# First stage: four tap matmuls for half of a causal convolution, or one matmul, four scaled copies and three sums

## The diff under test

The first half is now projected like the second, by one matmul. ScalarE reads it from PSUM four times and writes four copies to SBUF, each multiplied by one tap per channel and shifted by 0 to 3 steps. GpSimd adds the four copies with three sums, and ScalarE takes silu of the result from SBUF. The tap weights and their load go. ScalarE's list has the copies of the next batch ahead of the gates of this one, the sigmoid of the routing scores stands before the first silu, and `convolve` waits for the gate of its own half alone (`u1_ready`). `scaled` and `conv0` have two buffers.

```diff
@@ tensors
-    taps = sb("taps", [P, TAPS, P])
-    W_tap = sb("W_tap", [P, TAPS, P])
-    tap_columns = sb("tap_columns", [P, TAPS])
+    tap_columns = sb("tap_columns", [P, HALVES, TAPS])
+    scaled = sb("scaled", [P, 2, TAPS, SEQ])
+    conv0 = sb("conv0", [P, 2, SEQ])
@@ sync
-        sp.dma_start(taps[:], D["taps"]).then_inc(win_in, 16)
@@ gpsimd
+        nc.gpsimd.memset(scaled[:, :, 0:PAD, 0:PAD], 0.0).then_inc(pads_set, 1)
         pool.wait_ge(proj_in, 16 * n_proj)
+        pool.wait_ge(pads_set, 2)
+        for b in range(BATCH):
+            pool.wait_ge(xi0_kept, b + 1)
+            if b >= 2:
+                pool.wait_ge(u_ready, b - 1)
+            x, c = scaled[:, b % 2], conv0[:, b % 2, :]
+            nc.gpsimd.tensor_tensor(c, x[:, 3, :], x[:, 2, :], ALU.add).then_inc(conv0_step, 1)
+            pool.wait_ge(conv0_step, 2 * b + 1)
+            nc.gpsimd.tensor_tensor(c, c, x[:, 1, :], ALU.add).then_inc(conv0_step, 1)
+            pool.wait_ge(conv0_step, 2 * b + 2)
+            nc.gpsimd.tensor_tensor(c, c, x[:, 0, :], ALU.add).then_inc(conv0_ready, 1)
         pool.wait_ge(ident_in, 16)
@@ scalar
-        def gates(b):
-            act.wait_ge(conv0_ready, b + 1)
-            nc.scalar.activation(u[:, b, 0, :], bank[:, XI, :], ACT.Silu, bias=conv_b[:, 0:1]).then_inc(u0_ready, 1)
+        def keep_xi(b):
+            if b < BATCH:
+                if b == 0:
+                    act.wait_ge(pads_set, 2)
+                if b >= 2:
+                    act.wait_ge(conv0_ready, b - 1)
+                act.wait_ge(xi0_ready, b + 1)
+                for tap in range(PAD, -1, -1):
+                    late = PAD - tap
+                    ins = nc.scalar.activation(scaled[:, b % 2, tap, late:], bank[:, XI, 0:SEQ - late], ACT.Copy,
+                                               scale=tap_columns[:, 0, tap:tap + 1])
+                ins.then_inc(xi0_kept, 1)
+
+        def gate_rest(b):
             act.wait_ge(res_ready, b + 1)
             nc.scalar.activation(sres[:, b], bank[:, RES:RES + 2, :], ACT.Silu).then_inc(sres_ready, 1)
+
+        def gates(b):
+            keep_xi(b + 1)
             act.wait_ge(conv_ready, b + 1)
-            nc.scalar.activation(u[:, b, 1, :], conv[:], ACT.Silu, bias=conv_b[:, 1:2]).then_inc(u_ready, 1)
+            nc.scalar.activation(u[:, b, 1, :], conv[:], ACT.Silu, bias=conv_b[:, 1:2]).then_inc(u1_ready, 1)
+            act.wait_ge(conv0_ready, b + 1)
+            nc.scalar.activation(u[:, b, 0, :], conv0[:, b % 2, :], ACT.Silu, bias=conv_b[:, 0:1]).then_inc(u_ready, 1)
...
-        gates(0)
+        keep_xi(0)
         act.wait_ge(logits_ready, 1)
         nc.scalar.activation(scores[:].rearrange("p a b -> p (a b)"), logits, ACT.Sigmoid).then_inc(scores_ready, 1)
+        gate_rest(0)
+        gates(0)
+        gate_rest(1)
         gates(1)
         low_rank(0)
         for b in range(2, BATCH):
+            gate_rest(b)
             gates(b)
             absolute(b - 2)
             low_rank(b - 1)
@@ vector
-            if b == 0:
-
-                dve.wait_ge(win_in, 32)
-                for k in range(TAPS):
-                    ins = nc.vector.tensor_tensor(W_tap[:, k, :], W_in[:, 0:P], taps[:, k, :], ALU.mult)
-                ins.then_inc(tap_ready, 1)
...
             if not isinstance(b, int) or b > 0:
-                dve.wait_ge(u_ready, b)
+                dve.wait_ge(u1_ready, b)
@@ tensor
             if not first:
-                pe.wait_ge(u0_ready, b)
-            for tap in range(TAPS):
-                mm = nc.tensor.matmul(bank[:, XI, :], W_tap[:, tap, :], xnP[:, b, tap:tap + SEQ],
-                                      start=(tap == 0), stop=(tap == TAPS - 1))
-            mm.then_inc(conv0_ready, 1)
+                pe.wait_ge(xi0_kept, b)
+            nc.tensor.matmul(bank[:, XI, :], W_in[:, 0:P], xnP[:, b, PAD:], start=True, stop=True).then_inc(xi0_ready, 1)
...
-        pe.wait_ge(tap_ready, 1)
+        pe.wait_ge(win_in, 16)
```

More of the change, by code:

```diff
@@ L120, in prepare @@
     ident_in, small_in, win_in, proj_in = sem("ident_in"), sem("small_in"), sem("win_in"), sem("proj_in")
-    eps_set, pads_set, a_ready, a_neg, tap_ready = (sem(n) for n in ("eps_set", "pads_set", "a_ready", "a_neg", "tap_ready"))
+    eps_set, pads_set, a_ready, a_neg = (sem(n) for n in ("eps_set", "pads_set", "a_ready", "a_neg"))
     stat_done, aggr_done, std_done, rstd_done, xn_ready, turned, xnT_ready = (sem(n) for n in (
@@ L127, in prepare @@
         "xi_ready", "res_ready", "u_ready", "sres_ready", "low_kept", "low_ready", "z_ready"))
-    conv_step, conv_ready, conv0_ready, u0_ready = (sem(n) for n in ("conv_step", "conv_ready", "conv0_ready",
-                                                                     "u0_ready"))
+    conv_step, conv_ready, conv0_step, conv0_ready, xi0_ready, xi0_kept, u1_ready = (sem(n) for n in (
+        "conv_step", "conv_ready", "conv0_step", "conv0_ready", "xi0_ready", "xi0_kept", "u1_ready"))
     abs_done, expz_done, softlog_ready, zpos_done, delta_ready, skip_ready = (
@@ L318, in convolve @@
             if not isinstance(b, int) or b > 0:
-                dve.wait_ge(u_ready, b)
+                dve.wait_ge(u1_ready, b)
             xi = bank[:, XI + 1, :]
-            nc.vector.tensor_scalar(conv[:], xi, tap_columns[:, TAPS - 1:TAPS], None, ALU.mult).then_inc(conv_step, 1)
+            nc.vector.tensor_scalar(conv[:], xi, tap_columns[:, 1, TAPS - 1:TAPS], None, ALU.mult).then_inc(conv_step, 1)
             for back in range(1, TAPS):
@@ L325, in convolve @@
                 nc.vector.scalar_tensor_tensor(
-                    out=conv[:, back:], in0=xi[:, 0:SEQ - back], scalar=tap_columns[:, tap:tap + 1],
+                    out=conv[:, back:], in0=xi[:, 0:SEQ - back], scalar=tap_columns[:, 1, tap:tap + 1],
                     in1=conv[:, back:], op0=ALU.mult, op1=ALU.add
@@ L1562 @@
         "x": I["L0_attn_x"], "W_in": I["L0_attn_W_in"],
-        "taps": np.broadcast_to(I["L0_attn_conv_w"][0:P, 0, :].T[None], (P, TAPS, P)),
-        "conv_b": halves(I["L0_attn_conv_b"]), "tap_columns": I["L0_attn_conv_w"][P:, 0, :],
+        "conv_b": halves(I["L0_attn_conv_b"]), "tap_columns": halves(I["L0_attn_conv_w"][:, 0, :]),
         "W_x": np.concatenate([w_x[:, :, DT_RANK:], w_x[:, :, 0:DT_RANK]], axis=2), "W_dt": I["L0_attn_W_dt"],
```

## The computation

```python
xn = _layernorm(x)
xr = xn @ W_in                                  # W_in 128 x 512
xi, res = jnp.split(xr, 2, axis=-1)             # 256 channels each
xc = jax.lax.conv_general_dilated(xi.transpose(0, 2, 1), conv_w, window_strides=(1,),
         padding=[(3, 0)], feature_group_count=256) + conv_b[None, :, None]   # 4 taps a channel, causal
u = jax.nn.silu(xc.transpose(0, 2, 1))
dbc = u @ W_x                                   # 256 x 40
delta = jax.nn.softplus(dbc[..., :8] @ W_dt + b_dt)
# then the scan over 512 steps with 16 states a channel, times silu(res), @ W_out,
# a mixture of 32 experts (top 4 of sigmoid(xn @ gate_w)) on the same xn,
# and layer 1 (attention of 16 heads and a feed-forward part)
```

## The kernel as it stood

| what | value |
|---|---|
| median of 3 runs | 655.5 us (655.26 to 660.11) |
| profiled execution | 660.34 us, its span 658.6 us |
| mean granted TensorE clock in it | 0.938 |
| TensorE matmul busy | 573.2 us (87%) |
| VectorE busy | 490.5 us (74%) |
| ScalarE busy | 329.0 us (50%) |
| GpSimd busy | 277.0 us (42%) |
| the first stage | from 0 to about 87.3 us |

### Profiler output for the unedited kernel

How to read it: one execution, slowest core, us unless ns; L and a number is a source line. 1 busy time by engine, 2 the same in 40 slices (tenths; PEclk the granted TensorE clock), 3 DMA queues, 4 the chain that set the end, 5 groups by cost and what they waited for, 6 DMA issues and landing times. The chain is left out here.

```text
span 658.6 us, 8034 instructions
## 1 busy us (share of the span) xinstructions
PE 573.2 (87%) x2712; PEld 248.2 (38%) x2712; DVE 490.5 (74%) x745; ACT 329.0 (50%) x485; POOL 277.0 (42%) x227
## 2 busy tenths in 40 slices
PE   3998069999999999999998869996899999999985
PEld 1532022333333233323332335554445455555443
DVE  6483649998999989998999385666657767766731
ACT  2538468665656465657661113120345655555563
POOL 2000027997999888988989722130000000000000
PEclk9899569999999999999999969996569999999999
DMA  8122753344434432534221200732001020111000
GB/s 279 44 69 82 257 191 124 133 142 145 145 128 143 159 144 91 165 118 155 82 77 33 79 14 10 243 107 100 26 26 50 26 65 27 50 43 50 3 18 16
DMA packets 42918, 63.56 MB, mean 97 GB/s; under 512 B 4856, under 2 KB 20128, under 8 KB 42496
## 3 DMA queue, kind: packets, MB, share of 16 engines
q1 hardware_dynamic: 42720, 62.98, 28.8%
q0 software_dynamic: 160, 0.10, 0.1%
HBM read 50.94 MB, written 11.93 MB: 95 GB/s over the span
## 5 line engine op out<-in xcount | busy, mean ns | idle before, releaser
L769 POOL TENSOR_TENSOR hC<-h,c_rep 128x1024 f32<-128x1024 f32 x64 | 150.9, 2358 | 100.4 <-DVE h L752 99.0
L1413 DVE TENSOR_REDUCE rowmax<-bank 128x1 f32<-128x384 f32 (+3 forms) x176 | 106.8, 638 | 56.3 <-PE bank L1234 56.3
L752 DVE TENSOR_TENSOR_SCAN h<-dA,bank 128x1024 f32<-128x1024 f32 x64 | 146.3, 2286 | 2.1
L670 ACT ACTIVATE dA<-delta_rep,A 128x512 f32<-128x512 f32 (+1 forms) x128 | 81.7, 709 | 27.5 <-DVE h L752 27.3
L1373 ACT ACTIVATE probs<-bank 128x896 f32<-128x896 f32 x64 | 58.7, 917 | 65.9 <-PE bank L1268 65.5
L775 POOL TENSOR_TENSOR weighted<-hidden,w_rep 128x512 f32<-128x512 f32 x64 | 81.3, 1270 | 17.9 <-PE bank L609 17.0
L1214 POOL COPY v_aug<-v_all 128x32 f32<-128x32 f32 x64 | 10.4, 209 | 183.3 <-PE bank L1284 174.7
L744 DVE TENSOR_TENSOR bank<-du_rep,bank 128x1024 f32<-128x1024 f32 x64 | 78.2, 1222 | 2.0 <-PE bank L577 2.0
L680 ACT ACTIVATE silu_g<-bank 128x512 f32<-128x512 f32 x68 | 40.0, 597 | 75.9 <-PE bank L587 75.5
L596 PE MATMUL bank<-xnP,gate_v 128*128 128x512 f32 x128 | 69.3, 623 | 6.7 <-DVE hidden L732 6.1
L1232 PE MATMUL bank<-k_rows,q_rows 80*128 80x128 bf16 (+3 forms) x256 | 68.3, 335 | 5.9 <-PEq L1519 5.4
(11 more groups left out here) (180 smaller groups left out, 759.7 us busy)
## 6 DMA issues: line engine op xcount, KB each, us to landing
w_rep<-comb_dram SPq DMA_DIRECT2D x64, 256.0 KB, 3.1
delta_rep<-delta_dram SPq DMA_DIRECT2D x32, 256.0 KB, 3.8
du_rep<-du_dram SPq DMA_DIRECT2D x32, 256.0 KB, 3.5
c_rep<-c_dram SPq DMA_DIRECT2D x16, 256.0 KB, 3.4
q_rows<-q_stack SPq DMA_DIRECT2D x16, 192.0 KB, 2.6
k_rows<-k_stack SPq DMA_DIRECT2D x16, 192.0 KB, 2.9
delta_dram<-delta SPq DMA_DIRECT2D x3, 512.0 KB, 6.5
du_dram<-du SPq DMA_DIRECT2D x3, 512.0 KB, 7.2
```

Of the source, the lines that this page charges most:

```text
L670: ins = nc.scalar.activation(dA[:, n % A_SLOTS, g, g:], delta_rep[:, r % REP_SLOTS, g, g:], ACT.Exp, scale=scale)
L752: nc.vector.tensor_tensor_scan(row(h[:, n % 2]), row(dA[:, n % A_SLOTS]), row(bank[:, DBU:DBU + 2, :]), 0.0, ALU.mult, ALU.add).then_inc(s ...
L769: nc.gpsimd.tensor_tensor(hC[:, n % C_SLOTS], h[:, n % 2], c_rep[:, q, :].unsqueeze(1).to_broadcast([P, 2, SEQ]), ALU.mult).then_inc(hC_do ...
L1413: nc.vector.reduce_max(rowmax[:, i, heads[0]:heads[-1] + 1], src, AX_X).then_inc(max_done, 1)
```

## On the chip

The edit cost 1.2% of the run time.

| | before | after |
|---|---|---|
| runs beside each other, median (4 each) | 655.93 us (655.26 to 660.11) | 667.86 us (664.57 to 669.69) |
| ratio to before, with 95% interval | | 1.0121 (1.0075 to 1.0168) |
| span of the profiled execution | 658.6 us | 667.9 us |
| start of the scan's stage in it | 87.28 us | 94.77 us |
| mean granted TensorE clock, 0 to 87 us | 0.85 | 0.79 |

The runs of either kernel spread over 5 us. This text goes by the ratio with its interval: 1.2% or 7.9 us, and by the interval 4.9 to 11.0. The two medians alone stand 11.9 us apart, a little outside it. That the change made the kernel slower is sure; how much slower is less so. Of the 9.3 us between the spans, 7.5 lie in the first stage. The other 1.8 lie in the stages behind, whose code is the same.

The account below looks back on a forecast made before the run. The scan's start was taken to wait for VectorE's delta of batch 0, held by ScalarE's order: about +4.6 us, plus 0 to 3.5 us for TensorE's clock, summed as +4.7 to +8 us; forecast 661.3 us, range 657.0 to 666.5.

Parts of the forecast that it names:

- a delay of delta passes one for one to the end: First stage: the scan's start waits for batch 0's delta, 65.63 us on VectorE; about +4.6 us passes one for one.
- The start of the stage is 1 us earlier: First stage: its front comes 1 us earlier, so convolution 2 ends near 43.5 us instead of 44.3.
- four copies (2.5 us), two gates (the silu of either half, 1.4) and an absolute value (1.25) in a row: ScalarE behind the projections: these put the positive part of batch 0 at 50.8 us instead of 46.25.
- GpSimd is idle there and works a batch ahead, so its part is hidden.: First stage: GpSimd's three added sums, 1.276 us each, 3.8 us together, cost no time.
- the 43.5 forecast: VectorE, first stage: forecast end of convolution 2 in us, instead of 44.3, from the front coming 1 us earlier.
- Two projections, 1.9 us together: TensorE, behind convolution 2: two projections take 1.9 us before ScalarE's copies.
- a separate 0 to 3.5 us: TensorE: idle gaps may lower its clock, a product 2.04 us against 0.9; two to four on the path add this.
- The sum: Whole kernel: order about +4.6 us and clock 0 to 3.5, together +4.7 to +8 us; forecast 661.3 us.
- The other side: Loop: tap products held it; saving 2.7 us in three batches and one table load gives 650 us; faster by over 1%: 0.04.

## Review

### Why the prediction was right in direction and a little low

The main cause of the measured time, 1.0121 times the time before (1.0075 to 1.0168), is the order of ScalarE's list. The four copies of the next batch stand ahead of the absolute value of an earlier one, and wait for a projection that itself waits for VectorE's convolution; ScalarE idled 10.1 us there. With the same copies and sums, but the four copies moved behind the rest of each batch's list, the scan's stage started at 86.9 us instead of 94.8 (before the change 87.3), and the kernel took 1.0025 (0.9993 to 1.0057) times the time before. In that run VectorE still lost about 2.9 us beside GpSimd's sums, and TensorE's mean granted clock from 0 to 87 us was no higher (0.77 against 0.79), so neither of these is the main loss.

Point by point:

- **The next stage, the scan, waits for stored rows of delta, so a delay of delta passes one for one to the end.** Held nearly. Delta of batch 0 was 8.1 us later, the scan's stage 7.5 us.
- **The start of the stage is 1 us earlier.** Held: the convolution of batch 1 ended at 32.0 us instead of 33.2.
- **Behind the projections ScalarE does four copies (2.5 us), two gates (the silu of either half, 1.4) and an absolute value (1.25) in a row, before VectorE can take the positive part of batch 0.** Held in kind and size: 2.3, 1.2 and 1.3 us.
- **"GpSimd is idle there and works a batch ahead, so its part is hidden."** This step failed; it put the sums' cost for VectorE at nothing. They were done in time, but three of VectorE's operations for the routing of the experts took 1.64 us instead of 0.69 beside them, 2.85 us more in all, and the convolution of batch 2 ended at 45.9 us instead of the 43.5 forecast. With the sums alone left out (and with them three of the four taps of this half) those operations were back at 0.69 us. The scan's stage then started no earlier (95.1 us): as the trace reads, TensorE at its lower clock was the next to be late, which no run isolates. With the copies moved as well, leaving out the sums brought the stage start from 86.9 to 84.9 us.
- **Two projections, 1.9 us together.** Too small: they took 3.3 us until ScalarE could start. TensorE's granted clock from 45 to 50 us was 0.66, where the loop before had 1.00. The prediction had the lower clock as a separate 0 to 3.5 us, and it came at 1.4 us here.
- **The sum.** The positive part of batch 0 was forecast at 50.8 us; the terms named (43.5, 1.9, 2.5, 1.4, 1.25) add up to 50.55. It stood at 54.1, which is 3.5 us more: 2.4 us by the later end of the convolution, 1.4 by the clock, less 0.3 of smaller terms. Forecast were 4.7 to 8 us in all; the stage took 7.5 more, and the ratio gives 7.9. That this still lies inside is partly luck: the upper part of the sum was meant for the clock, which took 1.4 us of it, and the contention with GpSimd, priced at nothing, filled most of the rest. The central 661.3 us was some 2 us low by the ratio (1.0121 times 655.5 is 663.4), and the likeliest outcome named was a change within 1% (0.52, against 0.44 for slower by over 1%). The raw median of 667.86 us lies above the range of 657.0 to 666.5.
- **The other side: the tap products were what held the loop, and the kernel takes 650 us.** Fell. With the copies moved behind, the kernel is only level with the one before (1.0025). The products were worth something: with the sums left out as well, the scan's stage started at 84.9 us against 87.3 before. With the order as it was changed that was lost, and in the better order the sums took back 1.9 of these 2.4 us.

What stays open is the exact price of the lower clock. With filler matmuls ahead of and behind the projections of batch 3 these took 0.85 us each, but the fillers ahead of them ended 1.1 us after the projections could have started. Behind them the clock fell again, and the kernel took 1.0103 (1.0065 to 1.0142) times the time before.

### What to carry to other kernels

Where each engine has a fixed list, ask of every operation put in early what it waits for and which finished work behind it in the list will wait along. Here moving four cheap copies behind work whose inputs were ready brought back 7.9 us of stage time without a saved instruction. An "idle" GpSimd is not free if it slows VectorE's operations beside it, as here those over two SBUF tiles and in one run a cast: look at their durations, not at GpSimd's idle share.

### What the runs showed of the hardware

Beside a GpSimd sum of two SBUF tiles (128 x 512 float32) a VectorE operation on two SBUF tiles of that size took 1.64 us instead of 0.69, and the GpSimd sum 1.59 instead of 1.27. The starts lay 1.67 and 1.68 us apart on VectorE, 1.59 and 1.67 on GpSimd, which looks as if each waited for the other in turn. Without the sums all seven such operations of the routing took 0.69 us. In the run with the copies last, a VectorE cast of 128 x 128 elements, with a single SBUF input, took 1.20 us beside a sum, where it took 0.23 in the other runs. So one SBUF input is no safe sign by itself.

With less work and longer gaps TensorE had a lower granted clock: 0.79 on average from 0 to 87 us, against 0.85 before. The gaps that the bad order made are not the only reason, for with the copies moved behind, and the same products gone, it was 0.77. The windows view (stretch, its length, busy us and instructions, granted clock, DMA share, GB/s) of the kernel before:

```profile
45.00:50.00 5.00, 5.00 (x12) 1.00 0.03 7
50.00:55.00 5.00, 5.00 (x12) 1.00 0.00 0
55.00:60.00 5.00, 4.53 (x13) 1.00 0.16 59
```

and of the kernel after:

```profile
45.00:50.00 5.00, 4.02 (x6) 0.66 0.02 9
50.00:55.00 5.00, 1.37 (x4) 0.84 0.00 2
55.00:60.00 5.00, 4.36 (x5) 0.50 0.03 7
```

From 55 to 60 us TensorE was nearly as long busy with 5 instructions at the lower of its two levels (1.2 GHz, 0.50) as before with 13 at the full one (2.4 GHz). It had been idle for over 4 us (4.27) before that. A product pair for z took 3.75 us there against 1.98. The Trainium skill, page "TensorE: Matmul & The Clock Gate", section "What's actually happening", says that the throttled state is the default and that activity releases it; these rows agree.
